# Moving the row gathers of a routed-expert kernel off its end, with eight output buffers and two PSUM banks for down products

## Chip, cores and metric

One NeuronCore of a Trainium2 chip runs the whole kernel. The metric is device time in microseconds; the time before is the median of three runs.

## The reference, cut to what matters

Three residual blocks over 2048 tokens of 256 values: a causal cross-attention, a gated layer with ternary weights, and a mixture of 16 experts of width 176, of which each token uses its 6 best. The change touches only the last block.

```python
x = x + xattn(layernorm(x), ctx_512, Wq, Wkv_expand, Wout)
x = x + bitlinear_glu(layernorm(x), w_gate, g_gate, w_down, g_down)
h = layernorm(x)                                   # 2048 x 256
scores = softmax(h @ gate_w.T)                     # 2048 x 16
topk_w, topk_idx = top_k(scores, 6)                # cw: the 6 weights, else 0
for e in range(16):
    out = (silu(h @ w_gate[e].T) * (h @ w_up[e].T)) @ w_down[e].T
    y = y + cw[:, e:e + 1] * out
x = x + y
```

## The kernel before

The kernel is written engine by engine; what an engine does in a row is the order of the code, and semaphores tie the engines together. The change lies in `moe_stage`. There the 2048 tokens are 16 tiles of 128. Tiles 0 to 3 are part 0 and tiles 4 to 15 part 1 (`PARTS`). For each part GpSimd scatters every token's normed row six times into a DRAM table, `slots`, sorted by expert and padded to blocks of 128 rows: 39 blocks for part 0 (`NA`), 87 for part 1 (`NB`). Two loops then run over the 126 blocks, with a gap of three positions between them (`GAP`).

A block `t` goes through the engines over several steps. SyncE loads its rows into one of seven `hin` buffers. TensorE transposes them (`turned`) and multiplies with the expert's gate and up weights (`front`, six matmuls of 352 columns). ScalarE takes the silu, VectorE multiplies (`product`), TensorE transposes the result, and three steps later `back` makes the down products: five matmuls into one PSUM bank, `psOut`, which is a part of `psY`. `block_out` on ScalarE copies them to one of four output buffers `y` (`YBUF`, in `x_tok`). Products in fp32r come in a high and a low part, which ScalarE and VectorE make (`turned_high`, `turned_low`). The profile's rows name the tensors of these steps: `psY` is the bank of down products, `x_tok` holds the `hin` and `y` buffers, `h_rows` the buffers `got` of gathered rows.

Blocks of the first loop are stored to the DRAM table `y_rows`. When all are stored, GpSimd gathers them back (`gather`, L1424): four token tiles by six choices, 24 indirect loads of 128 rows of 1 KB. Six of them make a token tile, which VectorE then adds up in four steps (`gathered`, L1941 to L1949), the last of them into `k.x`. Two `got` buffers hold the rows, so the first gather of the third tile waits for the last addition of the first (`s_fa`).

Blocks of the second loop go another way. GpSimd adds each to one of three DRAM tables `sums` with an indirect accumulating DMA (`add_rows`, L1436). It waits for the output copy (`s_y`), for the row numbers `ids` that ScalarE copied (`s_id`, eight columns), and for the add three places before it, which went to the same table, to have landed (`s_acc`). An output buffer is free again when its accumulate has landed (`buffer_free`).

GpSimd's order in these stretches: eight gathers (`GAP_GATHERS`), then 87 adds with one gather behind the fifth and every seventh after it (`GATHER_FIRST`, `GATHER_APART`), ten in all up to three token tiles (`LOOP_TILES`), then the last six gathers. VectorE adds up the gathered tiles 0, 1 and 2 in the steps that `ADD_AT` names, and SyncE stores tiles 0 and 1 at the blocks of `OUT_AT`.

Behind the loop SyncE waits for all accumulates, loads the three sums in four chunks of 384 KB each (twelve loads), VectorE adds them (L1972, L1974), and SyncE stores each chunk. VectorE adds up the last gathered tile behind the last chunk, and SyncE stores tiles 2 and 3 last.

Of the kernel before, what the change touches and what calls it, by code (L numbers as in the profile page):

```python
# [11 lines left out]
ALU = mybir.AluOpType  # L12
ACT = mybir.ActivationFunctionType
# [3 lines left out]
B, S, D = 32, 64, 256  # L17
# [1116 lines left out]
NA, NB = BLOCKS  # L1134
# [9 lines left out]
OFF_D0, OFF_D1, OFF_D0_LO = 4 * GU, 4 * GU + D, 4 * GU + 2 * D  # L1144
# [5 lines left out]
YBUF = 4  # L1150
SUMS = 3
# [2 lines left out]
GAP = 3  # L1154
POSITIONS = TILES + GAP
ACT_STORES = 10
IDS = 8
COUNT, RANK, PAST_SUM, EXPERT = range(1, 5)
PICKED, BLOCKED, PAST = range(1, 4)
I32 = mybir.dt.int32  # L1160
# [2 lines left out]
def place(t):  # L1163

    return t if t < NA else t + GAP


def tile_at(p):

    if p < 0 or NA <= p < NA + GAP or p >= POSITIONS:  # L1170
        return None
    return p if p < NA else p - GAP
# [37 lines left out]
def moe_stage(nc, k):  # L1210

    with ExitStack() as ctx:
# [36 lines left out]
        share = b.sb("share", [P, 4])  # L1249
        ids = b.sb("ids", [P, IDS], I32)  # L1250

        kx = k.x[:, TA:NT, :].rearrange("p n d -> p (n d)")
        hin = [kx[:, n * ROW:(n + 1) * ROW] for n in range(HIN)]
        y = [kx[:, HIN * ROW + n * D:HIN * ROW + (n + 1) * D] for n in range(YBUF)]
        sg = [sg_buf[:, n, :] for n in range(2)]
        hT_hi, hT_lo = ([t[:, n, 0:DC, :] for n in range(2)] for t in (hp_hi, hp_lo))
        aT_hi, aT_lo = ([t[:, n, DC:2 * DC, :] for n in range(2)] for t in (hp_hi, hp_lo))
# [6 lines left out]
        psY = b.ps("psY", [P, 512])  # L1264
        psW = b.ps("psW", [P, 2, 512])
        psD = b.ps("psDown", [P, 512])
# [6 lines left out]
        psExpert = psY[:, NT * E:NT * E + NB]  # L1273
        psRows = [t[:, :, :].rearrange("p (c t) q -> p c (t q)", c=DC) for t in psT]
        psGU = [psA[:, n, 0:GU] for n in range(2)]
        psOut = psY[:, 0:D]

        (s_gwT, s_gwhi, s_gwlo, s_row, s_T, s_hi, s_lo, s_const) = (b.sem("r_" + n) for n in (
            "gwT", "gwhi", "gwlo", "row", "T", "hi", "lo", "const"))
# [7 lines left out]
        s_acc = [b.sem(f"e_acc{n}") for n in range(SUMS)]  # L1287
# [9 lines left out]
        def fin(c, a):  # L1297

            at_col = (c * SUMS + a) * CHUNK * D
            return flat_w[:, at_col:at_col + CHUNK * D].rearrange("p (n d) -> p n d", n=CHUNK)  # L1300

        def buffer_free(eng, t):


            if t < 0:
                return
            if t < NA:
                eng.wait_ge(s_ys[t % YBUF], 16 * (t // YBUF + 1))
            else:
                eng.wait_ge(s_acc[(t - NA) % SUMS], 16 * ((t - NA) // SUMS + 1))  # L1310

        STORE_LAG = 10
        GAP_GATHERS, GATHER_FIRST, GATHER_APART, LOOP_TILES = 8, 4, 7, 3
        LOOP_GATHERS = LOOP_TILES * TOPK
        ADD_AT = (NA + 8, NA + 34, NA + 76)
        OUT_AT = (NA + 22, NA + 48)

        def gather_after(i):

# [4 lines left out]
        with nc.Block() as block:  # L1324
            @block.sync
            def _(sp):
# [15 lines left out]
                def next_expert(e):  # L1342
                    need(sp, s_gu, e - RING + 1)
                    need(sp, s_d, e - RING + 1)
                    load_expert(sp, k, e)
# [5 lines left out]
                for t in range(TILES):  # L1351
# [6 lines left out]
                    if turn == 0 and EARLY + RING <= e < E:  # L1358
                        next_expert(e)
                    if t in OUT_AT:  # L1360
                        n = OUT_AT.index(t)
                        sp.wait_ge(s_fa, 4 * n + 4)
# [6 lines left out]
                for c in range(CHUNKS):  # L1369
                    sp.wait_ge(s_add, 2 * c + 2)  # L1370
                    sp.dma_start(k.out_v[:, TA + CHUNK * c:TA + CHUNK * (c + 1), :], fin(c, 0)).then_inc(s_out, 16)
                for n in range(len(OUT_AT), TA):
                    sp.wait_ge(s_fa, 4 * n + 4)
# [4 lines left out]
            def _(pool):  # L1378
# [50 lines left out]
                def add_rows(t):  # L1429

                    i = t - NA
                    pool.wait_ge(s_y, t + 1)
                    pool.wait_ge(s_id, i + 1)
                    if i >= SUMS:
                        pool.wait_ge(s_acc[i % SUMS], 16 * (i // SUMS))
                    pool.indirect_dma_start(  # L1436
                        out=k.sums[i % SUMS],
                        out_offset=bass.IndirectOffsetOnAxis(ap=ids[:, i % IDS:i % IDS + 1], axis=0),
                        in_=y[t % YBUF], in_offset=None, compute_op=ALU.add).then_inc(s_acc[i % SUMS], 16)

                for q in range(NPART):
                    pool.wait_ge(s_slot, q + 1)
# [6 lines left out]
                for i in range(NB):  # L1449
                    add_rows(NA + i)  # L1450
                    m = gather_after(i)
                    if m is not None:
                        gather(m)
# [4 lines left out]
            def _(pe):  # L1458
# [124 lines left out]
                def weights(off, col, count=D):  # L1583
                    return k.W[:, bass.ds(off + col, count)]
# [17 lines left out]
                def back(t, off):  # L1602


                    buf = (place(t) + 3) % 2
                    pe.wait_ge(s_lo, pairs_done + place(t) + 4)
                    if t < E:
                        pe.wait_ge(s_dlo, t + 1)
                    if t >= 1:
                        pe.wait_ge(s_y, t)  # L1610
                    hi, lo = aT_hi[buf], aT_lo[buf]
                    nc.tensor.matmul(psOut, lo[:, 0, :], weights(off, OFF_D0), start=True, stop=False)  # L1612
                    nc.tensor.matmul(psOut, hi[:, 0, :], weights(off, OFF_D0_LO), start=False, stop=False)  # L1613
                    nc.tensor.matmul(psOut, hi[:, 0, :], weights(off, OFF_D0), start=False, stop=False)  # L1614
                    nc.tensor.matmul(psOut, lo[:, 1, :], weights(off, OFF_D1), start=False, stop=False)  # L1615
                    nc.tensor.matmul(psOut, hi[:, 1, :], weights(off, OFF_D1), start=False, stop=True).then_inc(s_G2, 1)  # L1616

                pe.wait_ge(s_table, NPART)
                offs = {}
# [7 lines left out]
                for s in range(POSITIONS + 2):  # L1627
                    t, coming, past_two = tile_at(s), tile_at(s + 1), tile_at(s - 2)
                    if t is not None:
                        front(t, offs[t])  # L1630
                    if coming is not None:
                        offset(coming)
                    if t is None and past_two is not None:
                        back(past_two, offs[past_two])
                    if s <= POSITIONS:
                        turned(s + 2)
                    if s % 2 == 0 and EARLY + s // 2 < E:
                        gate_up(EARLY + s // 2)
                    if t is not None and past_two is not None:
                        back(past_two, offs[past_two])  # L1640
                    if s % 2 and EARLY + s // 2 < E:
                        down(EARLY + s // 2)

            @block.scalar
            def _(act):
# [64 lines left out]

                def block_out(t):
                    act.wait_ge(s_G2, t + 1)
                    buffer_free(act, t - YBUF)
                    nc.scalar.activation(y[t % YBUF], psOut, ACT.Copy).then_inc(s_y, 1)  # L1714

                def block_stored(t):

# [3 lines left out]
                def block_ids(t):  # L1721

                    i = t - NA
                    act.wait_ge(s_hin[t % HIN], 16 * (t // HIN + 1))
                    if i >= IDS:
                        act.wait_ge(s_acc[(i - IDS) % SUMS], 16 * ((i - IDS) // SUMS + 1))
                    nc.scalar.activation(ids[:, i % IDS:i % IDS + 1],
                                         hin[t % HIN][:, ID_COL:ID_COL + 1].bitcast(I32), ACT.Copy).then_inc(s_id, 1)
# [3 lines left out]
                for s in range(POSITIONS + 2):  # L1732
                    t, coming, past_two = tile_at(s), tile_at(s + 1), tile_at(s - 2)
# [22 lines left out]
            def _(dve):  # L1756
# [128 lines left out]
                def down_low(e):  # L1885
                    dve.wait_ge(s_dhi, e + 1)
                    d0, d1, d0_lo = (k.W[:, e * WS + o:e * WS + o + D] for o in (OFF_D0, OFF_D1, OFF_D0_LO))
                    nc.vector.tensor_tensor(d0_lo, psD[:, 0:D], d0.bitcast(F32), ALU.subtract)
                    nc.vector.tensor_tensor(d1[64:P, :], psD[64:P, D:2 * D], d1[64:P, :].bitcast(F32), ALU.subtract
                                            ).then_inc(s_dlo, 1)  # L1890
# [64 lines left out]
                for s in range(POSITIONS + 2):  # L1955
# [9 lines left out]
                    if s % 2 and EARLY + s // 2 < E:  # L1965
                        down_low(EARLY + s // 2)
                    for n, first in enumerate(ADD_AT):
                        if t is not None and 0 <= t - first < 4:
# [15 lines left out]
def build(nc, x, ctx_in, Wq, Wkv, Wout, w_gate, g_gate, w_down, g_down, gate_w, e_gate, e_up, e_down, out):  # L1984
    k = Kept()
    with ExitStack() as ctx:
# [67 lines left out]
        k.out_v = out.rearrange("b s d -> (b s) d").rearrange("(n p) d -> p n d", p=P)  # L2054
        k.W = b.sb("w_experts", [P, E * WS], F32R)
        moe_stage(nc, k)


# [20 lines left out]
```

## Time and profile before

| | us |
|---|---|
| median of 3 runs | 598.38 |
| lowest and highest | 595.3, 598.86 |
| the profiled execution, its own time | 599.67 |
| its span in the profile | 597.9 |
| second loop, GpSimd's first to last accumulate (start) | 393.56 to 571.23 |
| from there to the end of the span | 26.7 |

All times below come from the one profiled execution and count from the start of its span. PE is TensorE, DVE VectorE, ACT ScalarE, POOL GpSimd, SP SyncE. A row of a timeline gives the start and the duration of an instruction, its engine, line and operation, out<-in, and in brackets how long the engine had stood idle before it and what ended that. "issue" means that nothing shown was waited for. An indirect DMA is shown on POOL for as long as GpSimd works at it; its transfer goes on after that and appears in the chain as "DMA sums<-x_tok,ids".

### The profile page before, as it was taken

How to read it: one execution, taken by the hardware profiler on the slowest of the kernel's cores; microseconds unless marked ns; L12 is line 12 of the kernel's file. 1: busy time of each engine (PE TensorE's matmuls, PEld its weight loads, DVE VectorE, ACT ScalarE, POOL GpSimd, SP SyncE). 2: the span in 40 equal slices, each digit the busy share in tenths (PEclk: the TensorE clock that was granted, in tenths of full speed). 3: DMA queues.
4: the chain of work that ended last, by engine and by line, in shares of the span. 5: the costliest groups of instructions: out<-in, count | busy, mean ns of one | idle time of the engine just before them, and what ended most of it. 6: DMA issues, size and time to landing. Idle time of an engine off the chain costs nothing.

```text
span 597.9 us, 13765 instructions
## 1 busy us (share of the span) xinstructions
PE 494.3 (83%) x3930; PEld 423.0 (71%) x3952; DVE 427.5 (71%) x1233; ACT 353.2 (59%) x765; POOL 408.5 (68%) x465
## 2 busy tenths in 40 slices
PE   5788999896888865693998999799999999999800
PEld 4567778674555543572998999689998999999800
DVE  5776778868998965797786767367667667668515
ACT  3586665555887973362675666356666666666500
POOL 5743957674886764476777776288887888888860
PEclk9999999979998986596998999799999999999955
DMA  9999994000000004397799775578887888888678
GB/s 253 332 327 328 327 328 159 1 1 2 2 1 2 1 0 147 110 283 244 234 311 301 243 248 192 160 153 149 149 143 132 152 146 146 145 141 138 69 205 320
DMA packets 89653, 100.47 MB, mean 168 GB/s; under 512 B 15328, under 2 KB 83696, under 8 KB 89456
## 3 DMA queue, kind: packets, MB, share of 16 engines
q1 hardware_dynamic: 67744, 69.04, 38.3%
q0 software_dynamic: 18288, 28.72, 25.0%
q10 hardware_dynamic: 3552, 1.84, 1.1%
q8 instruction: 38, 0.62, 0.5%
q14 instruction: 31, 0.25, 0.1%
HBM read 43.11 MB, written 56.46 MB: 167 GB/s over the span
## 4 chain that ended last, share of the span: by engine, by line
PE 32%; DMA 10%; issue 8%; DVE 5%; POOL 3%; ACT 2%; SPq 1%; ACTq 0%; POOLq 0%; DVEq 0%
DMA sums<-x_tok,ids 7%; PE psA L1596 4%; PE psA L1599 4%; PE psA L1597 4%; PE psT L1575 3%; POOL sums L1436 3%; PE psT L1579 3%; PE psY L1612 2%; DMA w_experts<-sums 2%; PE psY L1613 2%; PE psY L1615 2%; PE psY L1614 2%; PE psY L1616 2%; PE psDown L1521 1%; SPq L1368 1%
## 5 line engine op out<-in xcount | busy, mean ns | idle before, releaser
L1436 POOL DMA_INDIRECT sums<-x_tok,ids x87 | 135.1, 1553 | 30.5 <-issue 18.0
L1410 POOL DMA_INDIRECT slots<-h_rows,slot x96 | 93.7, 976 | 43.1 <-issue 40.2
L1931 DVE TENSOR_TENSOR hp_lo<-psT,hp_hi 128x512 fp32r<-128x512 f32 (+1 forms) x132 | 87.9, 667 | 25.0 <-ACT hp_hi L1702 14.8
L1702 ACT ACTIVATE hp_hi<-psT 128x512 fp32r<-128x512 f32 (+1 forms) x132 | 76.4, 579 | 19.6 <-PE psT L1575 9.7
L1596 PE MATMUL psA<-w_experts,hp_lo 128*128 x252 | 84.6, 336 | 2.9 <-DVE hp_lo L1931 1.6
L1918 DVE SCALAR_TENSOR_TENSOR act<-psA,share,sg 128x128 f32<-128x128 f32 x126 | 44.2, 351 | 59.2 <-ACT sg L1709 57.9
L1599 PE MATMUL psA<-w_experts,hp_hi 128*128 x252 | 82.7, 328 | 0.0
L1597 PE MATMUL psA<-w_experts,hp_hi 128*128 x252 | 82.6, 328 | 0.0
L1709 ACT ACTIVATE sg<-psA 128x176 f32<-128x176 f32 x126 | 40.0, 317 | 63.7 <-PE psA L1599 63.4
L1714 ACT ACTIVATE x_tok<-psY 128x256 f32<-128x256 f32 x126 | 48.5, 385 | 30.7 <-DMA sums<-x_tok,ids 21.7
L1612 PE MATMUL psY<-w_experts,hp_lo 128*128 x126 | 46.5, 369 | 7.4 <-DVE hp_lo L1931 4.0
L1575 PE MATMUL psT<-ident,x_tok 128*128 128x128 f32 x252 | 50.2, 284 | 2.0 <-issue 1.9
L1596 PEld LDWEIGHTS psA<-w_experts,hp_lo 128*128 128x128 f32 x252 | 48.5, 193 | 3.9 <-issue 3.9
L1597 PEld LDWEIGHTS psA<-w_experts,hp_hi 128*128 128x128 f32 x252 | 48.9, 194 | 0.0
L1599 PEld LDWEIGHTS psA<-w_experts,hp_hi 128*128 128x128 f32 x252 | 48.6, 193 | 0.0
L1579 PE MATMUL psT<-ident,act 128*128 128x128 f32 x252 | 48.3, 274 | 0.0
L635 POOL TENSOR_TENSOR wd_nat<-wg_nat,g_hid 128x1024 f32<-128x1024 f32 x16 | 37.8, 2360 | 14.1 <-DVE wg_nat L436 14.1
L557 POOL TENSOR_SCALAR kbd<-k_sb,headmask 128x512 f32<-128x512 f32 x32 | 21.5, 690 | 35.1 <-ACT k_sb L709 35.0
L1575 PEld LDWEIGHTS psT<-ident,x_tok 128*128 128x128 f32 x252 | 33.0, 144 | 9.3 <-issue 5.0
L1921 DVE SCALAR_TENSOR_TENSOR act<-psA,share,sg 128x96 f32<-128x96 f32 x126 | 38.9, 309 | 0.0
L1424 POOL DMA_INDIRECT h_rows<-y_rows,slot x24 | 25.0, 1042 | 19.1 <-issue 18.8
L715 ACT ACTIVATE prob<-sub 128x512 f32<-128x512 f32 x32 | 20.1, 631 | 30.3 <-DVE sub L350 30.1
(266 smaller groups left out, 1396.8 us busy)
## 6 DMA issues: line engine op xcount, KB each, us to landing
x_tok<-slots SPq DMA_DIRECT2D x126, 144.0 KB
slots<-pad_row SPq DMA_DIRECT2D x1, 12528.0 KB, 58.2
slots<-pad_row SPq DMA_DIRECT2D x1, 5616.0 KB, 20.0
w_experts<-sums SPq DMA_DIRECT2D x12, 384.0 KB, 8.2
y_rows<-x_tok SPq DMA_DIRECT2D x29, 128.0 KB, 3.4
sums<-pad_row SPq DMA_DIRECT2D x2, 1664.0 KB, 13.4
d_stage<-in_L_ffn_w_down_dram SPq DMA_DIRECT2D x16, 176.0 KB
wg_nat<-in_L_attn_w_gate_dram SPq DMA_DIRECT2D x1, 2048.0 KB, 16.1
```

Source lines behind the costliest of these rows:

```text
L1410: pool.indirect_dma_start(out=k.slots[q], out_offset=bass.IndirectOffsetOnAxis(ap=slot[:, n, j:j + 1], axis=0), in_=hrow[:, n, :], in_offs ...
L1436: pool.indirect_dma_start(out=k.sums[i % SUMS], out_offset=bass.IndirectOffsetOnAxis(ap=ids[:, i % IDS:i % IDS + 1], axis=0), in_=y[t % YB ...
L1575: last = nc.tensor.transpose(psT[p % 2][:, c, :], hin[t % HIN][:, c * P:(c + 1) * P], k.ident[:, :])
L1579: last = nc.tensor.transpose(psT[p % 2][:, DC + c, :], act_buf[:, u % 2, c * P:(c + 1) * P], k.ident[:, :])
L1596: nc.tensor.matmul(out, hT_lo[p % 2][:, c, :], hi, start=(c == 0), stop=False)
L1597: nc.tensor.matmul(out, hT_hi[p % 2][:, c, :], weights(off, OFF_LO + c * GU, GU), start=False, stop=False)
L1599: last = nc.tensor.matmul(out, hT_hi[p % 2][:, c, :], hi, start=False, stop=(c == DC - 1))
L1612: nc.tensor.matmul(psOut, lo[:, 0, :], weights(off, OFF_D0), start=True, stop=False)
L1702: nc.scalar.activation(hp_hi[:, p % 2, first:end, :], psT[p % 2][:, first:end, :], ACT.Copy).then_inc(s_hi, 1)
L1714: nc.scalar.activation(y[t % YBUF], psOut, ACT.Copy).then_inc(s_y, 1)
L1918: nc.vector.scalar_tensor_tensor(out=act_buf[:, t % 2, 0:P], in0=up[:, UP:GU], scalar=by, in1=gate[:, 0:P], op0=ALU.mult, op1=ALU.mult)
L1931: nc.vector.tensor_tensor(hp_lo[:, p % 2, first:end, :], psT[p % 2][:, first:end, :], hp_hi[:, p % 2, first:end, :].bitcast(F32), ALU.subt ...
```

## The change

- Twelve gathers (two token tiles) instead of eight stand between the loops, twelve instead of ten in the second loop, now one behind every fifth add, and none behind the last add.
- The additions of all four gathered tiles stand in the loop (`ADD_AT` has four entries), and three of the four output stores (`OUT_AT`).
- In the second loop eight output buffers are used: the four of before, in another order, and four in `gu_stage` buffers whose weights have been used by then.
- `ids` has sixteen columns.
- Down products of the second loop alternate between `psY` and `psDown`, and TensorE waits for the copy before the last one instead of the last.

```diff
-IDS = 8
+IDS = 16
+DEEP = 8
...
+        spare = [k.gu_stage[n // 2][:, n % 2, :] for n in range(DEEP - YBUF)]
+        deep = [y[(NA + n) % YBUF] for n in range(YBUF)] + spare
+
+        def y_of(t):
+
+            return y[t % YBUF] if t < NA else deep[(t - NA) % DEEP]
+
...
-        psOut = psY[:, 0:D]
+        psOut = [psY[:, 0:D], psD[:, 0:D]]
...
-        GAP_GATHERS, GATHER_FIRST, GATHER_APART, LOOP_TILES = 8, 4, 7, 3
+        GAP_GATHERS, GATHER_FIRST, GATHER_APART, LOOP_TILES = 12, 4, 5, 4
         LOOP_GATHERS = LOOP_TILES * TOPK
-        ADD_AT = (NA + 8, NA + 34, NA + 76)
-        OUT_AT = (NA + 22, NA + 48)
+        ADD_AT = (NA + 8, NA + 12, NA + 44, NA + 76)
+        OUT_AT = (NA + 22, NA + 26, NA + 58)
...
-                        in_=y[t % YBUF], in_offset=None, compute_op=ALU.add).then_inc(s_acc[i % SUMS], 16)
+                        in_=y_of(t), in_offset=None, compute_op=ALU.add).then_inc(s_acc[i % SUMS], 16)
...
-                    if t >= 1:
+                    out = psOut[t % 2 if t >= NA else 0]
+                    if t > NA:
+                        pe.wait_ge(s_y, t - 1)
+                    elif t >= 1:
                         pe.wait_ge(s_y, t)
...
                     act.wait_ge(s_G2, t + 1)
-                    buffer_free(act, t - YBUF)
-                    nc.scalar.activation(y[t % YBUF], psOut, ACT.Copy).then_inc(s_y, 1)
+                    if t < NA + YBUF:
+                        buffer_free(act, t - YBUF)
+                    elif t >= NA + DEEP:
+                        buffer_free(act, t - DEEP)
+                    nc.scalar.activation(y_of(t), psOut[t % 2 if t >= NA else 0], ACT.Copy).then_inc(s_y, 1)
```

GpSimd's queue from the middle of the second loop to its end, before: `sums` rows are accumulates, `h_rows` rows gathers.

```order
L1424 DMA h_rows<-y_rows,slot 128x256
L1436 DMA sums<-x_tok,ids 1664x256 x7
L1424 DMA h_rows<-y_rows,slot 128x256
L1436 DMA sums<-x_tok,ids 1664x256 x19
L1424 DMA h_rows<-y_rows,slot 128x256 x6
```

And now (the lines have moved by eight; `gu_stage` holds the added output buffers):

```order
L1432 DMA h_rows<-y_rows,slot 128x256
L1444 DMA sums<-gu_stage,ids 1664x256
L1444 DMA sums<-x_tok,ids 1664x256 x4
L1432 DMA h_rows<-y_rows,slot 128x256
L1444 DMA sums<-gu_stage,ids 1664x256 x4
L1444 DMA sums<-x_tok,ids 1664x256 x4
```

The six gathers at the end are gone, and a gather stands behind every fifth add; behind the last gather stand 27 adds, of which the first eight are shown, instead of 19.

VectorE's queue at the end of the kernel, before, from the adding of the third chunk of the sums:

```order
L1972 TENSOR_TENSOR w_experts<-w_experts 128x768
L1974 TENSOR_TENSOR w_experts<-w_experts 128x768
L1972 TENSOR_TENSOR w_experts<-w_experts 128x768
L1974 TENSOR_TENSOR w_experts<-w_experts 128x768
L1941 TENSOR_TENSOR h_rows<-h_rows 128x768
L1946 TENSOR_TENSOR h_rows<-h_rows 128x256 x2
L1949 TENSOR_TENSOR x_tok<-x_tok,h_rows 128x256
```

And now:

```order
L1986 TENSOR_TENSOR w_experts<-w_experts 128x768
L1988 TENSOR_TENSOR w_experts<-w_experts 128x768
L1986 TENSOR_TENSOR w_experts<-w_experts 128x768
L1988 TENSOR_TENSOR w_experts<-w_experts 128x768
L1332 UNCONDITIONAL_BRANCH
```

The four additions of the last gathered tile have moved from behind the last chunk into the loop.

## Rows read from the trace of the kernel before

**Rows 1.** The table of windows, second loop.
```profile
core 0: us, PE busy (x) PEld busy (x) DVE busy (x) ACT busy (x) POOL busy (x), PEclk, DMA share, GB/s
405.00:560.00 155.00, 153.03 (x1114) 146.06 (x1113) 109.17 (x382) 101.02 (x297) 125.53 (x84) 1.00 0.84 141
```

**Rows 2.** TensorE's timeline, first matmul of down products (start us, us, ...).
```profile
430.25 0.36 PE L1612 MATMUL psY<-w_experts,hp_lo 128*128 x1
432.24 0.36 PE L1612 MATMUL psY<-w_experts,hp_lo 128*128 x1
```

**Rows 3.** The page's costliest groups: accumulates (busy us, mean ns, idle before).
```profile
L1436 POOL DMA_INDIRECT sums<-x_tok,ids x87 | 135.1, 1553 | 30.5 <-issue 18.0
```

**Rows 4.** GpSimd's timeline, one period of seven adds and a gather.
```profile
478.88 1.57 POOL L1436 DMA_INDIRECT sums<-x_tok,ids  x1 [0.30 <-issue]
491.85 1.08 POOL L1424 DMA_INDIRECT h_rows<-y_rows,slot  x1 [0.30 <-issue]
493.23 1.57 POOL L1436 DMA_INDIRECT sums<-x_tok,ids  x1 [0.30 <-issue]
```

**Rows 5.** ScalarE's timeline, first output copy of the second loop.
```profile
388.86 0.38 ACT L1714 ACTIVATE x_tok<-psY 128x256 f32<-128x256 f32 x1 [0.43 <-PE psY L1616]
```

**Rows 6.** GpSimd's timeline between the loops.
```profile
383.07 1.06 POOL L1424 DMA_INDIRECT h_rows<-y_rows,slot  x1 [12.07 <-issue]
384.43 1.01 POOL L1424 DMA_INDIRECT h_rows<-y_rows,slot  x1 [0.31 <-issue]
393.56 1.61 POOL L1436 DMA_INDIRECT sums<-x_tok,ids  x1 [0.30 <-ACT x_tok L1714]
```

**Rows 7.** The timelines of ScalarE and GpSimd, last copy and last adds.
```profile
568.76 0.38 ACT L1714 ACTIVATE x_tok<-psY 128x256 f32<-128x256 f32 x1 [1.49 <-PE psY L1616]
569.38 1.54 POOL L1436 DMA_INDIRECT sums<-x_tok,ids  x1 [0.30 <-ACT x_tok L1714]
571.23 1.54 POOL L1436 DMA_INDIRECT sums<-x_tok,ids  x1 [0.30 <-issue]
```

**Rows 8.** Who waited for whom, 381 to 572 us (total us, times, longest).
```profile
ACT x_tok L1714 <- DMA sums<-x_tok,ids: 21.7, 28, 2.0
PE psY L1612 <- ACT x_tok L1714: 3.0, 4, 1.3
```

**Rows 9.** GpSimd's timeline, the longest wait.
```profile
447.90 1.57 POOL L1436 DMA_INDIRECT sums<-x_tok,ids  x1 [0.30 <-issue]
455.39 1.54 POOL L1436 DMA_INDIRECT sums<-x_tok,ids  x1 [2.22 <-DMA sums<-x_tok,ids]
```

**Rows 10.** VectorE's timeline, last addition of the first gathered tile.
```profile
409.38 0.41 DVE L1949 TENSOR_TENSOR x_tok<-x_tok,h_rows 128x256 f32<-128x256 f32 x1
```

**Rows 11.** The chain behind the second loop (start us, us, what).
```profile
571.23 3.80 DMA sums<-x_tok,ids
593.57 0.88 DVE h_rows L1941
595.39 0.42 DVE x_tok L1949
```

**Rows 12.** DMA issues of 592 to 598 us, and SyncE's timeline there.
```profile
out_dram<-w_experts SPq DMA_DIRECT2D x1, 384.0 KB, 2.5
out_dram<-x_tok SPq DMA_DIRECT2D x2, 128.0 KB, 2.1
594.01 2.17 SPq L1374 DMA_DIRECT2D out_dram<-x_tok  x2
```

**Rows 13.** DMA queues, 577 to 592 us (packets, MB, share).
```profile
q0 software_dynamic: 240, 0.66, 11.8%
```

**Rows 14.** The timelines of ScalarE and GpSimd, landings of two adds.
```profile
497.79 0.39 ACT L1714 ACTIVATE x_tok<-psY 128x256 f32<-128x256 f32 x1 [0.70 <-DMA sums<-x_tok,ids]
503.81 0.39 ACT L1714 ACTIVATE x_tok<-psY 128x256 f32<-128x256 f32 x1 [0.40 <-DMA sums<-x_tok,ids]
498.81 1.54 POOL L1436 DMA_INDIRECT sums<-x_tok,ids  x1 [0.30 <-ACT ids L1727]
```

More of the change, by code:

```diff
@@ L1608, in back @@
                         pe.wait_ge(s_dlo, t + 1)
-                    if t >= 1:
+                    out = psOut[t % 2 if t >= NA else 0]
+                    if t > NA:
+                        pe.wait_ge(s_y, t - 1)
+                    elif t >= 1:
                         pe.wait_ge(s_y, t)
                     hi, lo = aT_hi[buf], aT_lo[buf]
[L1612 to L1616, printed above, removed]
+                    nc.tensor.matmul(out, lo[:, 0, :], weights(off, OFF_D0), start=True, stop=False)
+                    nc.tensor.matmul(out, hi[:, 0, :], weights(off, OFF_D0_LO), start=False, stop=False)
+                    nc.tensor.matmul(out, hi[:, 0, :], weights(off, OFF_D0), start=False, stop=False)
+                    nc.tensor.matmul(out, lo[:, 1, :], weights(off, OFF_D1), start=False, stop=False)
+                    nc.tensor.matmul(out, hi[:, 1, :], weights(off, OFF_D1), start=False, stop=True).then_inc(s_G2, 1)
                 pe.wait_ge(s_table, NPART)
```

## The prediction

> **What bounds the kernel now.** I read the page first (busy shares and the costliest groups), then the table of windows over the second loop, then GpSimd's timeline through that loop, then who waited for whom, and last the chain and the DMA queues behind the loop. About 1% is what a measurement of this kernel can tell from no change.
>
> In the second loop two engines are nearly full. TensorE is busy 153.03 of 155 us between 405 and 560 [rows 1], and its down products start every 2.00 us [rows 2]. GpSimd issues one indirect accumulate per tile. The group has 87 of them, 135.1 us busy and 30.5 us idle ahead [rows 3]; that is 1.90 us an add on average. Undisturbed, adds start every 1.84 to 1.85 us, 1.54 of work and 0.30 of gap. The gap is there even where nothing is waited for, so I count it as work: 1.845 us an add [rows 4, 7].
>
> Which of the two sets the end? The first output tile is written at 388.86 and ready at 389.25 [rows 5], but GpSimd is then still issuing the eight gathers of the gap, and its first add starts at 393.56 [rows 6]. It never catches up. ScalarE's last output copy starts at 568.76 and ends at 569.14, and GpSimd takes that tile only at 571.23, right behind the add before it [rows 7]. I paired all 87 copies with all 87 adds: none started less than 1.9 us after its copy ended. So GpSimd never waits for a tile. The waits of ScalarE for an accumulate to land (21.7 us in 28 waits) [rows 8] are the opposite: four output buffers hold TensorE down to GpSimd's pace. GpSimd alone is the bound, from 383.07 to the last add.
>
> Its own waits are small. Without any, the last add would start at 393.56 + 86 x 1.845 (158.7) + 10 gathers x 1.435 (14.4) = 566.6. Here 1.435 is what one gather in the loop costs: 478.88 to 493.23 is 14.35 us for seven adds and one gather, less 7 x 1.845 [rows 4]. It starts at 571.23, so waits are 4.6 us. The largest is 1.9 us over the usual gap, at 455.39, for the accumulate issued three adds earlier, at 447.90 [rows 9]: `add_rows` reuses a sum buffer only when that one has landed.
>
> **The change part by part.**
>
> *Four more gathers in the gap.* Eight take 393.56 - 383.07 = 10.49 us, 1.311 each [rows 6]. The start at 383.07 waits for the last stores of the first loop, which stay where they are. Twelve end at 383.07 + 15.73 = 398.80, so the first add is 5.2 us later. Nothing hides that, since the tile it wants has waited since 389.25.
>
> *Twelve gathers in the second loop instead of ten*, one behind every fifth add instead of every seventh: 2 x 1.435 = 2.9 us more.
>
> *No gathers at the end.* Six left GpSimd's queue, but behind its last add, where they lay beside the loads of the sums. That saves nothing in the chain but what their bytes and their additions cost there (below).
>
> *Waits of GpSimd.* An add can wait for the one three ahead only if no gather lies between (spacing then 5.54 us, with a gather 6.9). By the order before, 54 of 84 adds are exposed so; by the new one 48. At 4.6 us for 54 I expect 4.1. Bounds: none, which saves 4.6, and twice the old ones, 9.2, since the DMA engines are 84% busy in this stretch already [rows 1].
>
> *Wait added for gather 12* (first of the third tile): it needs the last addition of the first tile. That ran at 409.38, held up by the buffer stalls of that stretch [rows 10]. Behind step 11 of an unstalled TensorE it ends at about 407.9; GpSimd comes to the gather at 398.80 + 5 x 1.845 = 408.0. Behind this wait stand all later adds, so it would cost one for one; below 1 us. I take 0. The wait of gather 18 is met long before.
>
> *Eight buffers, sixteen id columns.* With a pace of 5 x 1.845 + 1.435 = 10.66 us per five tiles (2.13 each) against TensorE's 2.00, TensorE runs ahead until eight buffers are full, near tile 16, and then falls to GpSimd's pace. Since GpSimd has never lacked a tile, the value is nothing. Their worth is cover: the first tiles wait 9.5 us instead of 4.3, and with four buffers TensorE would have stood still for 5 us more. Over the last 27 adds (1.845 us each against 2.00) the lead of some 9 us shrinks by 4 and stays above zero.
>
> *Two banks for down products.* TensorE waited 3.0 us in all for the copy out of its one bank [rows 8]. It is not on the path, so zero. If it were, 3 us at most.
>
> *The third tile's output store and additions in the loop.* Four VectorE additions move; VectorE is busy 109.17 of 155 us [rows 1], so they are hidden.
>
> So the last add starts at 398.80 + 158.7 + 12 x 1.435 (17.2) + 4.1 = 578.8, against 571.23: **7.6 us later**.
>
> *The tail gives some back.* After the last load lands, VectorE adds two sums, then four additions of the last gathered tile, 593.57 to 595.81 [rows 11]. Only then could the last store go; the span ends at 597.9, 2.1 us later. Without them the last chunk's store (2.5 us to land) and the last tile's store, issued right behind it at 594.01, end the kernel [rows 12]. By issue times the end comes 1.8 us earlier; by bytes (the stretch to 596.1 carries the same 0.5 MB, and landing adds some 0.7) 1.1. I take 1.4. Between 577 and 592 the DMA engines are full, and the software queue, there only gathers, has 11.8% of 15 us = 1.8 us [rows 13]. I take that; between 0 (the first loads do not wait for it) and 3. Tail: 3.2 us, between 1.1 and 4.8.
>
> Sum: +7.6 - 3.2 = +4.4 us on the profiled execution's 599.67, so 604.1 (1.8 us of both lie outside the span of 597.9). That execution stood 1.3 us above the median 598.38 of the runs; on the median the same sum gives **602.8**.
>
> *A rule weighed against the rows.* Gathers denser among adds could delay the adds' landing. The add at 493.23 follows a gather [rows 4], and the copy that waited for it starts at 497.79, 4.6 us later; the add at 498.81 has none ahead and lets a copy go at 503.81, 5.0 us later [rows 14]. The one behind the gather is not the slower. The Trainium skill (DMA: Bandwidth & Descriptors, section SWDGE vs HWDGE vs iDMA) says that only one software queue is allocated, so a gather stands ahead of the next add in the same ring. By that rule alone the adds behind twelve instead of ten gathers would land later and the sum would move toward the first rival below, some 608; by the rows it stays at 602.8.
>
> **The rivals.**
>
> *Waits grow.* More of the ring's time goes to gathers and TensorE's loads run further ahead. Waits double to 9.2: +4.4 + 5.1 = +9.5, so about 608. For it: the wait at 455.39 shows that a landing over 5.5 us costs at once. Against it: fewer adds are exposed, and landings behind a gather are no slower.
>
> *Waits vanish and the tail gives its most.* +7.6 - 4.1 - 4.8 = -1.3, so 597: no change that could be told. For it: eight buffers let the loads finish earlier before the last adds. Against it: nothing in the change gives the accumulates another buffer; there are still three sums.
>
> *The other side: the output ring was the limit.* If the 0.30 us ahead of each add were a wait for a tile out of the four-deep ring, eight buffers would take it away, and TensorE's 2.00 us would set the end: last copy near 389.25 + 86 x 2.00 = 561, last add 562, 9 us before now, and with the tail about -12, so 586. It decides only if GpSimd's period can fall below TensorE's less the gathers, 2.00 - 0.29 = 1.71. Against it: the same 0.30 stands ahead of gathers that need no tile [rows 6]. The Trainium skill (Trainium Kernel Development and Optimization, section Best Practices) advises double buffering to overlap DMA with compute, which speaks for this rival; the pairing of copies and adds says the overlap was already complete.
>
> **How the numbers follow.** Forecast (GpSimd pays for the moved gathers, the tail gives less): 0.66. Waits grow: 0.14. Waits vanish: 0.16. Output ring: 0.04. The range takes in the forecast with its own bounds and most of both middle cases: 598.5 to 607.5. Over 1% slower means above 604.4: the first rival and a quarter of the forecast's spread, 0.31. Faster by over 1% (below 592.4): 0.04. Within 1%: 0.65.
>
> **What would show it.** In the changed profile: twelve gathers from about 383 to 398.8; 87 adds at 1.845 us with a gather behind every fifth; the last add near 579; ScalarE's waits for landings gone over the first 16 tiles and back after that; no gather behind the last add, and only two VectorE additions behind the last load; 18 to 20 us from the last landing to the end, against 22.9 now. It is wrong if GpSimd shows waits for ScalarE's copies, if the last add starts before 575, or if the additions of the moved tile hold up an engine that GpSimd waits for.

## The result, and the profile after

The changed kernel takes 602.53 us (median of 6 runs, 599.29 to 605.85) against 598.48 for the kernel before (median of 6 as well, the three of the table above among them): a ratio of 1.0077, 95% interval 1.0046 to 1.0109. It is slower by 0.8%: the whole interval lies above 1, so the loss is clear of noise, and it is under the 1% that the forecast named as its band of no change. Among all runs below, one of e5 took 827.3 us at a mean granted clock of 0.555, where all others had 0.91 or more, and is left out.

The profiled execution took 599.29 us with a span of 597.6, hardly less than the 597.9 of before. This hides the change, because the two executions came to the gap between the loops at different times. GpSimd's timeline there (start us, us, then in brackets the idle time before):

```profile
378.12 1.06 POOL L1432 DMA_INDIRECT h_rows<-y_rows,slot  x1 [9.56 <-issue]
392.51 0.99 POOL L1432 DMA_INDIRECT h_rows<-y_rows,slot  x1 [0.30 <-issue]
393.81 1.61 POOL L1444 DMA_INDIRECT sums<-x_tok,ids  x1 [0.30 <-issue]
403.67 1.09 POOL L1432 DMA_INDIRECT h_rows<-y_rows,slot  x1 [0.81 <-ACT ids L1741]
```

The first gather starts at 378.12, 4.95 us sooner than before [rows 6], though nothing ahead of it was changed. In the fourteen profiles of this study, all with the same work up to there, it starts between 378.1 and 385.2. So the comparison counts from the first gather. Twelve gathers take 15.69 us, and the first add starts at 393.81.

One period of the new order, five adds and a gather, from the start of one add to the start of the sixth, and the add of the loop that waited longest, on GpSimd's timeline:

```profile
448.33 1.57 POOL L1444 DMA_INDIRECT sums<-x_tok,ids  x1 [0.31 <-DMA sums<-gu_stage,ids]
458.98 1.57 POOL L1444 DMA_INDIRECT sums<-gu_stage,ids  x1 [0.31 <-ACT gu_stage L1728]
510.81 1.54 POOL L1444 DMA_INDIRECT sums<-gu_stage,ids  x1 [1.20 <-ACT ids L1741]
```

The period is 10.65 us, against the 10.66 that the prediction counted. The view names `ids` for the wait at 510.81, but that add starts 0.76 us after the last semaphore update of the accumulate three before it, and 12.4 us after its own copy was ready. The two other adds that stood over 0.7 us, at 413.06 and 486.67, start 1.07 and 0.76 us after such an update and 11 to 13 us after their copies. So GpSimd's waits are for landings, whatever engine the view names.

The end of the loop, on ScalarE's timeline and on GpSimd's:

```profile
563.45 0.38 ACT L1728 ACTIVATE gu_stage<-psDown 128x256 f32<-128x256 f32 x1 [1.49 <-PE psDown L1627]
571.42 1.54 POOL L1444 DMA_INDIRECT sums<-gu_stage,ids  x1 [0.31 <-issue]
573.26 1.54 POOL L1444 DMA_INDIRECT sums<-gu_stage,ids  x1 [0.30 <-issue]
```

The last copy is ready at 563.83, the last add starts at 573.26, 9.4 us later; before, the same two were 2.1 us apart [rows 7]. TensorE has run further ahead, and GpSimd still adds at 1.85 us. From first gather to last add it is 195.14 us; before it was 188.16.

What stood ahead of the copies, from the list of who waited for whom over 376 to 574 us (total us, times, longest), and the table of windows:

```profile
ACT x_tok L1728 <- DMA sums<-x_tok,ids: 24.3, 24, 3.2
ACT gu_stage L1728 <- DMA sums<-gu_stage,ids: 21.8, 26, 2.0
core 0: us, PE busy (x) PEld busy (x) DVE busy (x) ACT busy (x) POOL busy (x), PEclk, DMA share, GB/s
400.00:555.00 155.00, 151.56 (x1099) 143.74 (x1098) 109.41 (x381) 93.14 (x292) 126.29 (x86) 1.00 0.81 142
```

ScalarE still waits for landed accumulates, 46.1 us in 50 waits, against 21.7 before [rows 8]. In this order, where GpSimd takes 2.13 us a block, twice the buffers only put the waits off: copies of blocks 0 to 13 wait for none, and from block 14 on the ring of eight is as full as the ring of four was. That is what a ring in front of the slower engine looks like. The waits themselves say little about the time: with the old order the same eight buffers leave 0.8 us of them, and the time does not change (e2).

The chain behind the loop:

```profile
573.26 3.59 DMA sums<-gu_stage,ids
592.28 0.97 DVE w_experts L1986
593.27 0.96 DVE w_experts L1988
q1 hardware_dynamic: 2074, 4.89, 101.0%
```

The last accumulate has landed at 576.85, and the span ends 20.75 us later, against 22.87 before [rows 11]. The software queue is gone from the DMA engines' time (hardware queue 101.0%, against 11.8% for the software queue in the corresponding stretch [rows 13]; the windows are 579 to 592 and 577 to 592 us), and VectorE's last instruction is the second addition of the last chunk.

### The profile page after: what moved, and what is told of

It is laid out like the page before. It is cut to its first block, busy times and chain, and to the rows that moved or that the text cites. A ratio compares the mean times of both kernels' runs of the same rounds, so it can differ in the third digit from the quotient of the medians.

```text
span 597.6 us, 13753 instructions
## 1 busy us (share of the span) xinstructions
PE 489.5 (82%) x3930; PEld 418.4 (70%) x3952; DVE 427.5 (72%) x1233; ACT 346.9 (58%) x765; POOL 408.8 (68%) x465
## 4 chain that ended last, share of the span: by engine, by line
PE 40%; DMA 6%; issue 5%; DVE 5%; POOL 2%; SPq 2%; ACT 1%; POOLq 0%; ACTq 0%; DVEq 0%
PE psA L1604 6%; PE psA L1607 6%; PE psA L1605 6%; PE psT L1583 4%; PE psT L1587 4%; DMA sums<-x_tok,ids 3%; PE psY L1623 2%; DMA w_experts<-sums 2%; POOL sums L1444 1%; PE psY L1624 1%; PE psY L1627 1%; PE psY L1626 1%; PE psY L1625 1%; PE psDown L1623 1%; PE psDown L1529 1%
## 5 line engine op out<-in xcount | busy, mean ns | idle before, releaser
L1444 POOL DMA_INDIRECT sums<-x_tok,ids x44 | 68.2, 1549 | 14.7 <-issue 8.9
L1444 POOL DMA_INDIRECT sums<-gu_stage,ids x43 | 67.2, 1563 | 14.1 <-issue 7.7
L347 DVE TENSOR_REDUCE mx<-psUp 128x8 f32<-128x512 f32 x32 | 21.9, 686 | 16.5 <-PE psUp L937 16.3
```

What stands on the lines that cost most here:

```text
L1444: pool.indirect_dma_start(out=k.sums[i % SUMS], out_offset=bass.IndirectOffsetOnAxis(ap=ids[:, i % IDS:i % IDS + 1], axis=0), in_=y_of(t), ...
```

## The experiments

Three numbers are read from each profile: from the start of the first gather to the start of the last add; the waits in it, which are what is left of first add to last add after 86 x 1.845 and 1.435 for each gather in the loop; and the tail, from the start of the last add to the end of the span. Times are medians; the kernel before was run beside each (598.2 to 599.3). The span is given to 0.1 us, so a tail is good to 0.05. One profile stands for each row; e3 and e3b, and e7 and e7b, are the same kernel twice, and differ by up to 1.4 us in the stretch and in the waits. Tails behind the same order differ by up to 0.8 us (changed, e1, e8).

| kernel | time | ratio to before (95%) | first gather to last add | waits | tail |
|---|---|---|---|---|---|
| before | 598.48 | | 188.16 | 4.65 | 26.67 |
| changed | 602.53 | 1.0077 (1.0046-1.0109) | 195.14 | 3.56 | 24.34 |
| e1, order alone | 610.10 | 1.0170 (1.0136-1.0204) | 203.52 | 11.91 | 24.27 |
| e8, order alone, first tile added early | 603.16 | 1.0082 (1.0051-1.0114) | 194.67 | 2.87 | 23.55 |
| e2, buffers alone | 598.53 | 0.9991 (0.9964-1.0019) | 187.79 | 4.28 | 26.66 |
| e6, last additions late | 604.86 | 1.0102 (1.0048-1.0157) | 194.85 | 3.23 | 25.21 |
| e3, twelve gathers last, deep | 591.09 | 0.9851 (0.9779-0.9924) | 179.60 | 4.69 | 28.55 |
| e3b, the same again | 592.01 | 0.9890 (0.9848-0.9933) | 179.88 | 4.95 | 28.42 |
| e4, the same, four buffers | 595.59 | 0.9941 (0.9915-0.9966) | 181.77 | 6.86 | 28.49 |
| e7, deep, one bank | 589.27 | 0.9886 (0.9801-0.9972) | 178.71 | 3.80 | 28.52 |
| e7b, the same again | 593.27 | 0.9914 (0.9886-0.9943) | 180.10 | 5.18 | 28.58 |
| e9, third tile added earlier | 590.62 | 0.9880 (0.9829-0.9931) | 178.25 | 3.35 | 28.44 |
| e5, six gathers in the gap | 595.81 | 0.9969 (0.9943-0.9995) | 183.27 | 8.10 | 28.42 |
| e10, e5 with later additions | 592.13 | 0.9873 (0.9809-0.9938) | 178.92 | 3.74 | 28.87 |

### The order without the buffers (e1, e8)

The kernel before, with this alone:

```diff
-        GAP_GATHERS, GATHER_FIRST, GATHER_APART, LOOP_TILES = 8, 4, 7, 3
+        GAP_GATHERS, GATHER_FIRST, GATHER_APART, LOOP_TILES = 12, 4, 5, 4
...
-        ADD_AT = (NA + 8, NA + 34, NA + 76)
-        OUT_AT = (NA + 22, NA + 48)
+        ADD_AT = (NA + 8, NA + 12, NA + 44, NA + 76)
+        OUT_AT = (NA + 22, NA + 26, NA + 58)
```

> The kernel before with the gathers and additions in the changed order (12 in the gap, 12 in the loop, none behind it) and nothing else: four output buffers, eight id columns, one bank. Theory A (GpSimd's queue is the bound, so the moved gathers cost 7 us and the tail gives 2 back, and the added buffers are cover): first gather to last add 195 us plus a wait of 3 to 5 us ahead of gather 12, because with four buffers block 8 can be copied out only when add 4 has landed, and the last addition of the first gathered tile comes behind that. So 606 to 608, 1.3 to 1.6% over the kernel before. Theory B (buffers are worth nothing here, GpSimd's work alone counts): 602.5 as the changed kernel, no wait at gather 12 over 0.5 us. Theory C (the change's cost comes from the deeper buffers, through loads that run further ahead and slow the landings): 598 to 599.

It measured 610.1, above theory A's range. The three timelines (ScalarE, GpSimd, VectorE) around gather 12:

```profile
400.07 0.38 ACT L1714 ACTIVATE x_tok<-psY 128x256 f32<-128x256 f32 x1 [6.29 <-DMA sums<-x_tok,ids]
403.74 1.54 POOL L1436 DMA_INDIRECT sums<-x_tok,ids  x1 [0.30 <-issue]
414.25 1.09 POOL L1424 DMA_INDIRECT h_rows<-y_rows,slot  x1 [8.97 <-issue]
412.69 0.41 DVE L1949 TENSOR_TENSOR x_tok<-x_tok,h_rows 128x256 f32<-128x256 f32 x1
```

The copy of block 4 waits 6.29 us for a buffer, until add 0 has landed, so all engines come late to step 11. There VectorE ends the first gathered tile at 413.11, and only then can gather 12 go, 8.67 us later than its usual gap. The mechanism is the one of theory A. Its size was missed; I had left out the stall at block 4, which comes first.

> As e1_order_alone (four buffers, one bank, the changed order), but the first gathered tile is added up in steps 4 to 7 instead of 8 to 11. e1 waited 8.7 us ahead of gather 12 for those additions. Theory A (that wait is the whole worth of the eight buffers in the changed kernel; beside it the moved gathers cost the same with four): the wait shrinks to below 3 us and the time falls by as much, to 602 to 604, as the changed kernel. Rival (with four buffers GpSimd lacks blocks all along): it stays at 606 or more.

e8 differs from e1 in `ADD_AT = (NA + 4, NA + 12, NA + 44, NA + 76)`. It measured 603.16. GpSimd's timeline at gather 12:

```profile
408.60 1.54 POOL L1436 DMA_INDIRECT sums<-x_tok,ids  x1 [0.31 <-issue]
410.44 1.09 POOL L1424 DMA_INDIRECT h_rows<-y_rows,slot  x1 [0.30 <-DMA sums<-x_tok,ids]
```

No wait is left, and with four buffers and one bank the kernel stands where the changed one does. So the moved gathers and additions cost the 0.8% without any added buffer, and in this order the buffers only pay for a wait that it would otherwise have made. The four buffers are just enough: the lead of the copies over the adds falls from 4.4 us at block 61 to 0.27 at block 82, which is as close as an add ever follows its copy (e4 below), while in the changed kernel it is 9.3 us there.

### The buffers without the order (e2)

```diff
-        GAP_GATHERS, GATHER_FIRST, GATHER_APART, LOOP_TILES = 12, 4, 5, 4
+        GAP_GATHERS, GATHER_FIRST, GATHER_APART, LOOP_TILES = 8, 4, 7, 3
...
-        ADD_AT = (NA + 8, NA + 12, NA + 44, NA + 76)
-        OUT_AT = (NA + 22, NA + 26, NA + 58)
+        ADD_AT = (NA + 8, NA + 34, NA + 76)
+        OUT_AT = (NA + 22, NA + 48)
```

> The changed kernel with the gathers and additions in the order of before (8 in the gap, 10 in the loop, 6 behind it): eight buffers, sixteen id columns, two banks. Theory A (GpSimd never lacked a tile): no change, 598.5 within 1 us; first gather to last add 188 us within 1, each copy ready 8 us or more ahead of its add. Theory B (the output ring was the limit): TensorE's pace sets the end, some 586 to 590. Theory C (deeper buffers slow the landings): 602 or more, with GpSimd's waits for landings over 8 us in all.

It measured 598.53. ScalarE's last copy and GpSimd's last add, and from the list of waits over 384 to 574 us:

```profile
563.15 0.38 ACT L1728 ACTIVATE gu_stage<-psDown 128x256 f32<-128x256 f32 x1 [1.50 <-PE psDown L1627]
571.84 1.54 POOL L1444 DMA_INDIRECT sums<-gu_stage,ids  x1 [0.30 <-issue]
ACT x_tok L1728 <- DMA sums<-x_tok,ids: 0.4, 1, 0.4
ACT gu_stage L1728 <- DMA sums<-gu_stage,ids: 0.4, 1, 0.4
```

The copy is ready 8.3 us ahead of its add, instead of 2.1, and the add comes 187.79 us after the first gather, against 188.16. ScalarE's waits for landed accumulates have gone from 21.7 us to 0.8, and the time has not moved: they were never on the path. One part of the expectation failed: copies were not 8 us ahead all along, but 4 us at the start. Theories B and C fall.

### What the tail gives back (e6)

The changed kernel, with the last gathered tile added up behind the last chunk again (`ADD_AT` without its fourth entry, and the loop's end as before).

> The changed kernel, but the last gathered tile is added up behind the last chunk of the sums, as before; its gathers stay in the loop. It splits what the tail gives back. From the last add to the end of the span: 26.7 us before, 24.3 in the changed kernel. If the additions and the late store hold 1.0 us of it and the gathers' bytes 1.2 (as the changed kernel's profile reads), it is 25.3 here, 603.5 in all. If the bytes hold all of it, 24.3 and 602.5; if the additions do, 26.7 and 605.

The tail is 25.21. So 26.67 - 25.21 = 1.5 us of what the tail gives back is the gathers' bytes, and 25.21 - 24.34 = 0.9 the additions and the late store. With tails that differ by up to 0.8 us behind the same order, this split is rough. VectorE's timeline shows the late additions:

```profile
598.78 0.96 DVE L1988 TENSOR_TENSOR w_experts<-w_experts 128x768 f32<-128x768 f32 x1
599.66 0.95 DVE L1955 TENSOR_TENSOR h_rows<-h_rows 128x768 f32<-128x768 f32 x1
601.56 0.43 DVE L1963 TENSOR_TENSOR x_tok<-x_tok,h_rows 128x256 f32<-128x256 f32 x1
```

The time, 604.86, is higher than the 603.5 expected; the profile from the first gather on (220.1 us against 219.5) gives 0.6 more than the changed kernel. The rest is within the scatter of four runs, whose interval reaches from 1.0048 to 1.0157.

### The other way: more gathers behind the loop (e3, e4)

If GpSimd's queue is the bound, gathers should leave it, not enter it.

```diff
-        GAP_GATHERS, GATHER_FIRST, GATHER_APART, LOOP_TILES = 12, 4, 5, 4
+        GAP_GATHERS, GATHER_FIRST, GATHER_APART, LOOP_TILES = 8, 4, 7, 2
...
-        ADD_AT = (NA + 8, NA + 12, NA + 44, NA + 76)
-        OUT_AT = (NA + 22, NA + 26, NA + 58)
+        ADD_AT = (NA + 8, NA + 34)
+        OUT_AT = (NA + 22, NA + 48)
```

> The changed kernel with 8 gathers in the gap, 4 in the loop and 12 behind the last add (two token tiles, whose additions stand behind the third and the fourth chunk of the sums). Theory A: each gather taken out of GpSimd's queue ahead of the last add gives 1.4 us back, and costs 0.3 us of DMA behind it. First gather to last add 10.5 + 158.7 + 5.7 + about 6 of waits (72 of 84 adds exposed) = 181 us, 7 less than before; the tail 2 us longer; 593 to 594. Theory D (TensorE's 2.00 us a block takes over at once and with it waits for copies): last add not before 185 us after the first gather, 597 or more. Theory E (gathers behind the last add hold up the loads of the sums one for one): the tail 6 us longer or more, 598 or more.

> e3_late_deep once more, beside the one-bank form: 589 to 592, 1.2 to 1.5% under the kernel before.

591.09 and, run again, 592.01: 1.1 to 1.5% faster than the kernel before, and over 10 us faster than the changed one. First gather to last add fell by 8.6 us, for six gathers less in the loop; the tail grew by 1.9. That is theory A, though its 593 to 594 and its 181 us were too much, since the waits were 4.7 us and not 6; theories D and E fall. The last copy and add, and the DMA queues behind them (560 to 580 us):

```profile
556.18 0.38 ACT L1728 ACTIVATE gu_stage<-psDown 128x256 f32<-128x256 f32 x1 [1.49 <-PE psDown L1627]
558.65 1.54 POOL L1444 DMA_INDIRECT sums<-gu_stage,ids  x1 [0.30 <-issue]
q1 hardware_dynamic: 1851, 4.84, 66.4%
q0 software_dynamic: 693, 1.58, 26.3%
```

Copy and add are 2.1 us apart again: TensorE, at 2.00 us a block, is now nearly the bound too.

> The kernel before with the order of e3_late_deep (8, 4, 12): four output buffers, one bank. Theory A: GpSimd is still the bound, but its lead over TensorE's pace is small now, so stalls of TensorE for a buffer reach GpSimd: 0.5 to 3 us above e3_late_deep, 594 to 596, with some adds that wait for a copy. Theory B (buffers worth nothing as long as GpSimd is busy): equal to e3_late_deep within 0.5 us.

The kernel before in that order measured 595.59, 0.6% under before, 4.5 us over e3 and 3.6 over e3b. From e4's list of waits and GpSimd's timeline:

```profile
POOL sums L1436 <- ACT x_tok L1714: 9.5, 23, 0.6
564.01 1.54 POOL L1436 DMA_INDIRECT sums<-x_tok,ids  x1 [0.45 <-ACT x_tok L1714]
563.16 0.38 ACT L1714 ACTIVATE x_tok<-psY 128x256 f32<-128x256 f32 x1 [1.49 <-PE psY L1616]
```

Copies and adds paired one by one show the adds of blocks 53 to 82 starting 0.27 to 0.46 us behind the ends of their copies, and from block 59 on at TensorE's pace, 1.96 to 2.02 us. Here GpSimd does wait for blocks. (Of the 9.5 us in the list, 23 x 0.30 = 6.9 are the usual gap.) TensorE's stalls for a buffer early in the loop were never made good, and eight buffers avoid them. So the change's buffers are worth some 2 us in the stretch (181.77 against 179.60 and 179.88), but only under an order that takes GpSimd's surplus away.

### Two banks, and where the gathers stand (e7, e9, e5, e10)

> As e3_late_deep, but down products of the second loop go to the one bank psY again, and TensorE waits for the copy of the block before. Theory A (the second bank is off the path; the copy is ready before TensorE comes to the next down products unless it waits for a buffer): e3_late_deep within 1 us. Theory G (TensorE is nearly the bound in that kernel, so waits for the copy show): 1 to 3 us above it, with TensorE's waits for the copies over 3 us.

> e7_late_deep_onebank once more. Theory A (the second bank is off the path): within 1 us of e3b. Theory G: 1 to 3 us above it.

e7 is e3 with `psOut` twice in `psY` and TensorE waiting for `s_y` of the block before. The two runs of e7 lie at 589.27 and 593.27, those of e3 at 591.09 and 592.01, and none of the four profiles lists a wait of TensorE's down products for a copy. By time e7 lies 1.8 us below e3 and e7b 1.3 above e3b, both outside theory A's 1 us and in opposite directions, and theory G's waits are missing. The second bank shows no worth; the runs cannot tell 1 us.

> As e3_late_deep, with the additions of the third gathered tile one chunk earlier, behind the second chunk of the sums instead of the third, where VectorE waited 1.7 us for the next chunk. Theory A: 1 us less than e3_late_deep, some 590; the stretch from the last add to the end 27.5 us instead of 28.6. Rival: the third tile's rows have not landed by then, and the second tile of the chain waits: no gain or a loss of up to 2 us.

e9 measured 590.62 with a tail of 28.44, no shorter. VectorE's timeline shows why:

```profile
579.55 0.95 DVE L1986 TENSOR_TENSOR w_experts<-w_experts 128x768 f32<-128x768 f32 x1
583.10 0.96 DVE L1986 TENSOR_TENSOR w_experts<-w_experts 128x768 f32<-128x768 f32 x1 [1.61 <-DMA w_experts<-sums]
```

and in e3:

```profile
576.78 0.96 DVE L1986 TENSOR_TENSOR w_experts<-w_experts 128x768 f32<-128x768 f32 x1 [1.69 <-DMA w_experts<-sums]
580.90 0.95 DVE L1986 TENSOR_TENSOR w_experts<-w_experts 128x768 f32<-128x768 f32 x1
```

VectorE is free 1.6 us before the last chunk lands. Its additions start 22.1 us after the last add (583.10 - 560.96), in e3 22.2 (580.90 - 558.65). The tail waits for bytes, and the order of the additions ahead of the last chunk is hidden. Theory A was wrong. The rival's "no gain" came, but not for its reason: the third tile's additions start right behind the second chunk's, without a wait for rows.

> As e3_late_deep, with 6 gathers in the gap and 6 in the loop instead of 8 and 4. Theory A (only the number of gathers ahead of the last add counts, 1.31 us each in the gap and 1.43 in the loop, as long as a block waits for GpSimd): equal to e3_late_deep within 1 us, 590 to 592; first add 2.6 us sooner after the first gather, last add the same 180 us after it within 1. Theory F (the gap is free, since TensorE runs ahead there): 2.9 us over e3_late_deep.

e5 missed all of it: 595.81 us, and 183.27 in the stretch. The timelines of GpSimd and VectorE at step 34:

```profile
454.79 1.08 POOL L1432 DMA_INDIRECT h_rows<-y_rows,slot  x1 [0.30 <-issue]
452.32 0.69 DVE L1945 TENSOR_TENSOR hp_lo<-psT,hp_hi 128x512 fp32r<-128x512 f32 x1
457.70 0.96 DVE L1955 TENSOR_TENSOR h_rows<-h_rows 128x768 f32<-128x768 f32 x1 [4.69 <-DMA h_rows<-y_rows,slot]
```

VectorE was through with its work at 453.01 and came to the additions of the second tile, whose last gather GpSimd started only at 454.79. It stood 4.69 us until that had landed, and TensorE with it: two copies follow each other there in 7.07 us instead of 2.00. The lead of the copies fell from 7.6 us at block 33 to 1.05 at block 35, and from block 44 on most adds come 0.28 us behind their copies.

> e5_late_deep_gap6 with the additions of the second gathered tile in steps 44 to 47 instead of 34 to 37 (and its store at block 58). In e5 VectorE stood 4.7 us at step 34 for a gather that GpSimd had issued 3 us before, TensorE fell back, and from then on adds came right behind their copies. Theory A: without that hole it equals e3_late_deep, 590 to 592, first gather to last add 180 within 1.5. Theory F (gathers in the gap are cheaper by more than 0.12 us each, since TensorE runs ahead there): 593 or more.

With the additions ten steps later (`ADD_AT = (NA + 8, NA + 44)`, `OUT_AT = (NA + 22, NA + 58)`) it measured 592.13, and 178.92 us in the stretch. So a gather costs GpSimd nearly the same in the gap and in the loop, and as long as no engine is made to wait for it, only their number ahead of the last add counts.

## Why the prediction was right

The forecast was 602.8 and +4.4 us; the medians moved by 4.1 (602.53 - 598.48), and the two profiles, counted from the first gather, by 195.14 - 188.16 - (26.67 - 24.34) = 4.65. The mechanism is the forecast one, but the closeness of the sum is in part luck: the stretch grew by 0.6 us less than summed (6.98 against 7.6) and the tail gave 0.9 less back (2.3 against 3.2), and the two errors cancel in part. The steps:

- *GpSimd alone is the bound.* Right: e2 changes nothing although copies come 8 us early.
- *Four more gathers in the gap, 5.2 us.* 15.69 - 10.49 = 5.20.
- *Two more in the loop, 2.9 us.* The period of five adds and a gather was to be 10.66 and is 10.65. (The sum over the stretch, 6.98 = 5.20 + 2.87 - 1.09, is no test of this, since the waits are what the 1.435 leaves.)
- *Waits 4.1.* 3.56. Three profiles with this order have 3.56, 3.23 and 2.87 us (changed, e6, e8), two with the old one 4.65 and 4.28, so fewer waits are likely, by more than counted. But the same kernel twice differs by up to 1.4 us, so that the size came within 0.5 is luck. The spacing of three adds and a gather is 6.97 us, where the prediction has 6.9; nothing rests on it.
- *Gather 12 waits for nothing.* Wrong by 0.5 us. Its engine stood 0.81 us instead of 0.30, since the last addition of the first tile ended at 402.53, and the gather started 1.14 us later. The sum compared the two times, and had no term for the way from one engine to the other. (The view names `ids` for this wait; by the code a gather waits for `s_fa` alone, and 1.14 us stands in e1 and e6 too.) It is inside the 3.56.
- *Eight buffers worth nothing in themselves, and cover against 5 us of stalls.* Right in kind: e2 for the first half. For the second the cover was worth 8.7 us in e1, and nothing once the additions stood four steps earlier (e8). The lead of the copies was given as some 9 us, 5 at the end; it was up to 14 (block 56) and 9.4 at the end. The buffers were full from block 14, not 16.
- *Two banks, nothing.* No run contradicts it; one bank with eight buffers was tried only in the order of e3.
- *The tail gives back 3.2 (1.8 bytes, 1.4 additions and store).* Too much: 2.3, of which 1.5 and 0.9 by e6. This is the term that was mis-sized most; for the late store I had taken a value between the bound by bytes, 1.1, and the one by issue times, 1.8, and the bound by bytes was the nearer.
- *The rule on the one software queue.* The waits did not grow with denser gathers (4.65 to 3.56). From an add's start to the last update of its semaphore before the next add on it, adds 3 to 83 of the changed kernel take 4.10 us in the mean where a gather stands ahead (twelve) and 4.18 where none does (69). So the gathers delay no landing that could be told, and the forecast was right to stay with the rows. The one pair that it went by was no measure, though: in the kernel before, the ten behind a gather take 4.51 in the mean and the others 4.25.

Of the signs named ahead, two failed. The last add was to start near 579, and not before 575; it started at 573.26. And 18 to 20 us were to lie between last landing and end; it was 20.75. The second is the tail's missing microsecond. The first was put badly: it was given in time since the start of the span, which differs by up to 7 us between executions ahead of the part that changed, so it could have failed or held by that alone. From the first gather, 195.7 was forecast and 195.14 measured.

The rivals: waits did not double, nor vanish. The output ring as the limit is refuted for the order of before by e2, and for the new one by leads of 9 us and more; it comes true in part in e4.

## What to carry to other kernels

Pair the instructions of producer and consumer one by one: an engine that never starts sooner than some microseconds after its input is ready is the bound, and buffers in front of it only show up as a longer lead (e2). The producer's waits for a buffer do not tell this: they went from 21.7 us to 0.8 in e2 and to 46.1 in the changed kernel, and neither moved the bound. Move work off that engine's queue, behind its last urgent instruction, even into a stretch where it has to share a full DMA: here six gathers moved there give 8.6 us and cost 1.9, until the next engine is nearly the bound (e3, e4). When the order of dependent steps on two engines is moved, look at every place where one waits for the other's results (e1, e5): buffers added on one side let that engine come there before the other.

## What was not expected of the hardware

- A gather that waited for VectorE started 1.14 us after VectorE's instruction had ended, in three kernels (402.53 to 403.67 in the changed one, 413.11 to 414.25 in e1, 408.64 to 409.78 in e6). Accumulates that waited for ScalarE's copy started 0.27 us after it (e4). The difference was not looked into.
- The first gather came between 378.1 and 385.2 us in fourteen profiles with the same code ahead of it. It goes roughly with the clock that TensorE was granted: up to the first gather the mean is 0.94 in the changed kernel's profile (378.12) and 0.92 in that of before (383.07), and of the changed kernel's runs the fastest, 599.29 us, has a mean of 0.932 and the two slowest, 605.6 and 605.85, have 0.911 and 0.914. What lowers the clock in some executions is not shown. Most of the scatter of these kernels' times (599.3 to 605.9 for the changed one) may come from there; the stretch from the first gather on was read from one execution of each, two for e3 and for e7.
